# The end of an attention block in another order on the scalar, vector and GpSimd engines

## The diff under test

The residual of quarter 1 goes from a DVE addition to PE (iteration N-10). The statistics of quarter 1 move on DVE from iteration N-1 to N+2, and the projection of quarter 2 on PE from iteration N+3 to N+2. ACT copies the weights of steps N-2 and N-1 before the table load and the first square roots. The square roots of quarters 0 and 1 become one instruction, and so does their reciprocal, which DVE takes after the statistics of quarter 2; POOL computes their scale and shift and the outputs of quarter 0. SyncE stores quarter 1 first, then 0, then 3.

```diff
--- before.py
+++ after.py
@@ -859,16 +859,17 @@
     E_SLOTS = 3
     QUARTERS = 4
     LAST = QUARTERS - 1
+    EARLY = 2
     DVE_COPIES = N - s.B
     EW = s.TP
     VALUES_AFTER = range(HALF - 1, FIRST - 4, 4)
-    RESIDUAL_BESIDE = (N - 8,)
-    ADDED_LATE = 2
+    RESIDUAL_BESIDE = (N - 10, N - 8)
+    ADDED_LATE = 1
     WHOLE = s.H - 2
     COPIED_AFTER = (*range(2 * HALF_STEPS - 1, 2 * HALF_STEPS * WHOLE, 2 * HALF_STEPS), N - 11, N - 9, N - 3, N - 1)
     LAST_ADDED = tuple(range(WHOLE + 1, WHOLE + QUARTERS + 1))
-    MOMENTS_BESIDE = (N - 3, N - 1)
-    PROJECT_BESIDE = (N - 5, N - 3, N + 3)
+    MOMENTS_BESIDE = (N - 3, N + 2)
+    PROJECT_BESIDE = (N - 5, N - 3, N + 2)
     KEYS_OF = (PARTS, s.T - PARTS)
     OUT_ROWS = (((0, s.TT),), ((0, 112), (112, s.T - s.TT)))
     with ExitStack() as ctx:
@@ -929,6 +930,10 @@
         moments_done = sem("moments_done4")
         std_done = sem("std_done4")
         scale_step = sem("scale_step")
+        early_inverted = sem("early_inverted")
+        early_step = sem("early_step")
+        early_factors = sem("early_factors")
+        out_by_pool = sem("out_by_pool")
         out_by_dve = sem("out_by_dve")
         out_by_act = sem("out_by_act")
         out_stored = sem("out_stored")
@@ -1080,7 +1085,7 @@
             load_bd(HALVES - 2, 1)
             load_bd(HALVES - 1, 0)
             load_bd(HALVES - 1, 1)
-            for f, done, count in ((0, out_by_dve, 4), (1, out_by_act, 4), (LAST, out_by_dve, 8)):
+            for f, done, count in ((1, out_by_act, 4), (0, out_by_pool, 4), (LAST, out_by_dve, 4)):
                 sp.wait_ge(done, count)
                 store_output(sp, f)
             sp.wait_ge(out_stored, 16 * 2 * (len(OUT_ROWS[0]) + len(OUT_ROWS[1])))
@@ -1116,6 +1121,18 @@
                 pair, i = divmod(n + 3 * HALF_STEPS, 2 * s.B)
                 if 1 <= pair < s.H // 2 and i < s.PAIRS:
                     turn_queries(pair, i)
+
+            tiles = slice(0, 4 * EARLY)
+            pool.wait_ge(early_inverted, 1)
+            nc.gpsimd.tensor_tensor(shift[:, tiles], mv[:, tiles, 0], rstd[:, tiles], ALU.mult).then_inc(early_step, 1)
+            nc.gpsimd.tensor_scalar(scale[:, tiles], rstd[:, tiles], 1.0, None, ALU.add).then_inc(early_factors, 1)
+            pool.wait_ge(early_step, 1)
+            nc.gpsimd.tensor_scalar(shift[:, tiles], shift[:, tiles], -1.0, None, ALU.mult).then_inc(early_factors, 1)
+            pool.wait_ge(early_factors, 2)
+            a, batches = quarter(0)
+            for j in range(4):
+                nc.gpsimd.tensor_scalar(h_tiles[:, a, batches.start + j, :], result(0, j), scale[:, j:j + 1], shift[:, j:j + 1],
+                                        ALU.mult, ALU.add).then_inc(out_by_pool, 1)
 
         @block.tensor
         def _(pe):
@@ -1301,29 +1318,30 @@
                 if n - 3 >= DVE_COPIES:
                     copy_weights(nc.scalar.copy, act, n - 3, e_copied_by_act)
                 exps(n)
-            def deviation(f):
-                tiles = slice(4 * f, 4 * (f + 1))
-                act.wait_ge(moments_done, f + 1)
+            def deviation(f, end):
+                tiles = slice(4 * f, 4 * end)
+                act.wait_ge(moments_done, end)
                 nc.scalar.activation(std[:, tiles], mv[:, tiles, 1], ACT.Sqrt, bias=eps[0:s.TT, 0:1]).then_inc(std_done, 1)
 
             def outputs(f):
                 a, batches = quarter(f)
-                act.wait_ge(scale_step, 3 * (f + 1))
+                if f < EARLY:
+                    act.wait_ge(early_factors, 2)
+                else:
+                    act.wait_ge(scale_step, 3 * (f - EARLY + 1))
                 for j in range(4):
                     i = 4 * f + j
                     nc.scalar.activation(h_tiles[:, a, batches.start + j, :], result(f, j),
                                          ACT.Identity, bias=shift[:, i:i + 1], scale=scale[:, i:i + 1])\
                       .then_inc(out_by_act, 1)
 
-            copy_weights(nc.scalar.copy, act, N - 3, e_copied_by_act)
+            for n in range(N - 3, N):
+                copy_weights(nc.scalar.copy, act, n, e_copied_by_act)
             nc.scalar.activation(warm[:, :], eps[:, :], ACT.Sqrt)
-            for f in range(2):
-                deviation(f)
-            for n in range(N - 2, N):
-                copy_weights(nc.scalar.copy, act, n, e_copied_by_act)
+            deviation(0, EARLY)
             outputs(1)
-            for f in (2, LAST):
-                deviation(f)
+            for f in range(EARLY, QUARTERS):
+                deviation(f, f + 1)
             outputs(2)
             act.wait_ge(out_by_act, 8)
             store_output(act, 2)
@@ -1386,16 +1404,16 @@
             def factors(f):
 
                 tiles = slice(4 * f, 4 * (f + 1))
-                dve.wait_ge(std_done, f + 1)
+                dve.wait_ge(std_done, f - EARLY + 2)
                 nc.vector.reciprocal(rstd[:, tiles], std[:, tiles]).then_inc(scale_step, 1)
-                dve.wait_ge(scale_step, 3 * f + 1)
+                dve.wait_ge(scale_step, 3 * (f - EARLY) + 1)
                 nc.vector.scalar_tensor_tensor(shift[:, tiles], mv[:, tiles, 0], -1.0, rstd[:, tiles], ALU.mult, ALU.mult)\
                   .then_inc(scale_step, 1)
                 nc.vector.tensor_scalar(scale[:, tiles], rstd[:, tiles], 1.0, None, ALU.add).then_inc(scale_step, 1)
 
             def outputs(f):
                 a, batches = quarter(f)
-                dve.wait_ge(scale_step, 3 * (f + 1))
+                dve.wait_ge(scale_step, 3 * (f - EARLY + 1))
                 for j in range(4):
                     i = 4 * f + j
                     nc.vector.tensor_scalar(h_tiles[:, a, batches.start + j, :], result(f, j),
@@ -1438,14 +1456,11 @@
                     copy_weights(nc.vector.tensor_copy, dve, n - 3, e_copied)
                 if n in MOMENTS_BESIDE:
                     moments(MOMENTS_BESIDE.index(n))
-                if n == N + 1:
-                    factors(0)
-                    factors(1)
-                if n == N + 2:
-                    outputs(0)
-            for f in range(len(MOMENTS_BESIDE), QUARTERS):
-                moments(f)
-            for f in range(len(MOMENTS_BESIDE), QUARTERS):
+            moments(2)
+            dve.wait_ge(std_done, 1)
+            nc.vector.reciprocal(rstd[:, 0:4 * EARLY], std[:, 0:4 * EARLY]).then_inc(early_inverted, 1)
+            moments(LAST)
+            for f in range(EARLY, QUARTERS):
                 factors(f)
             outputs(LAST)
 
```

## What the kernel has to compute

```python
def _layernorm(x, axis=-1, eps=1e-05):
    m = jnp.mean(x, axis=axis, keepdims=True)
    v = jnp.var(x, axis=axis, keepdims=True)
    return (x - m) / jnp.sqrt(v + eps)
...
    scores = jnp.matmul(q_u, k.transpose(0, 1, 3, 2)) * scale + matrix_bd
    attn = jax.nn.softmax(scores.astype(jnp.float32), axis=-1).astype(x.dtype)
    out = jnp.matmul(attn, v)
    out = out.transpose(0, 2, 1, 3).reshape(B, T, Hh * d)
    return out @ Wo + bo
...
h = _L0_tok_ref(x, L0_tok_W, L0_tok_b, L0_tok_gamma, L0_tok_beta)
h = h + _L0_attn_ref(_layernorm(h, axis=-1), ...)
h = h + _L0_ffn_ref(_layernorm(h, axis=-1), ...)
```

## Baseline

| what | value |
|---|---|
| time, median of 3 runs | 306.01 us (305.94 to 306.12) |
| time of the profiled execution | 303.61 us |
| its span on the slowest core (core 1) | 301.8 us |
| spans of the 8 cores | 296.2 to 301.8 us |
| busy: PE, DVE, ACT, POOL | 90%, 72%, 55%, 35% of the span |
| POOL multiplication, 128x504 f32, L1114 | 1031 ns mean |
| ACT table load ahead of the square roots | 287.56, 1.28 us |
| DVE reciprocal, shift, scale of a quarter | 0.14 to 0.18 us each |
| DMA, mean over the span | 168 GB/s |

### Profiler output for the unedited kernel

One profiled execution on the slowest core, in us unless ns is written; L12 is line 12 of the kernel. 1 busy time (PEld: TensorE's weight loads), 2 busy tenths in 40 slices (PEclk: granted clock), 3 DMA queues, 4 the chain that ended last, 5 costly groups with the idle time before them and its releaser, 6 DMA issues.

```text
span 301.8 us, 5604 instructions; the slowest of 8 cores (296.2 to 301.8 us)
## 1 busy us (share of the span) xinstructions
PE 271.3 (90%) x1762; PEld 200.3 (66%) x1762; DVE 216.8 (72%) x599; ACT 166.4 (55%) x476; POOL 106.2 (35%) x129
## 2 busy tenths in 40 slices
PE   2999999999999999659698899999899998999980
PEld 2777978888888888534475566666566665666750
DVE  3669699999974003396728469979786879989864
ACT  2262740033030002359554899898989897957762
POOL 8300000004000000331190478547855594655510
PEclk9999999999999999987969579999999999999996
DMA  7980845151000000000479999999999999994013
GB/s 162 264 301 10 244 173 211 60 209 46 3 1 1 2 0 0 1 0 2 139 197 260 255 321 310 298 317 327 265 282 329 325 282 308 291 261 130 1 48 91
DMA packets 40949, 50.75 MB, mean 168 GB/s; under 512 B 2904, under 2 KB 38584, under 8 KB 39992
## 3 DMA queue, kind: packets, MB, share of 16 engines
q1 hardware_dynamic: 40396, 50.14, 56.1%
q10 hardware_dynamic: 524, 0.25, 0.4%
HBM read 28.35 MB, written 18.86 MB: 156 GB/s over the span
## 4 chain that ended last, share of the span: by engine, by line
PE 24%; DMA 8%; DVE 6%; ACT 5%; POOL 4%; issue 3%; SPq 0%; DVEq 0%; ACTq 0%; POOLq 0%
DMA bd<-scratch_scores 8%; PE e_p L1197 7%; PE o_p L1215 6%; PE s_p L1168 5%; ACT e_sb L1286 3%; POOL e_sb L1114 2%; PE raw_p L1152 2%; POOL q_rows L1099 1%; PE o_p L1184 1%; ACT raw_sb L1272 1%; DVE x_neg L1354 1%; PE raw_p L1134 1%; DVE q_stack L1417 1%; DVE y L1367 1%; PE raw_p L1237 1%
## 5 line engine op out<-in xcount | busy, mean ns | idle before, releaser
L1114 POOL TENSOR_TENSOR e_sb<-e_sb,inverse 128x504 f32<-128x504 f32 x64 | 65.7, 1031 | 51.6 <-DVE inverse L1343 51.5
L348 PE MATMUL gram_p<-x_parts 128*128 128x512 f32 (+1 forms) x312 | 77.7, 357 | 0.0
L1286 ACT ACTIVATE e_sb<-x_neg,neg_max 128x252 f32<-128x252 f32 x128 | 63.8, 504 | 14.2 <-DVE neg_max L1354 12.7
L348 PEld LDWEIGHTS gram_p<-x_parts 128*128 128x128 f32 x312 | 58.4, 188 | 10.6 <-issue 1.3
L1354 DVE CUSTOM_DVE_ANT_0 x_neg<-s_p,bd 128x252 f32<-128x252 f32 x128 | 48.1, 414 | 11.8 <-DMA bd<-scratch_scores 6.8
L1197 PE MATMUL e_p<-ident,e_sb 128*128 128x128 f32 x256 | 42.5, 290 | 3.9 <-DVE e_t L995 2.3
L995 DVE COPY e_t<-e_p 128x512 f32<-128x512 f32 x56 | 38.2, 683 | 9.0 <-PE o_p L1215 7.0
L351 PE MATMUL gram_p<-x_parts 128*128 128x512 f32 x104 | 41.1, 395 | 0.0
L1215 PE MATMUL o_p<-e_t,v_sb 128*32 128x128 f32 x512 | 40.7, 281 | 0.2 <-ACT e_t L995 0.2
L1272 ACT ACTIVATE raw_sb<-raw_p 128x272 f32<-128x272 f32 x110 | 37.1, 391 | 6.9 <-PE raw_p L1134 6.9
L1197 PEld LDWEIGHTS e_p<-ident,e_sb 128*128 128x128 f32 x256 | 28.8, 144 | 14.6 <-issue 5.6
(11 more groups left out here) (177 smaller groups left out, 346.4 us busy)
## 6 DMA issues: line engine op xcount, KB each, us to landing
scratch_scores<-raw_sb SPq DMA_DIRECT2D x32, 544.0 KB, 6.9
bd<-scratch_scores SPq DMA_DIRECT2D x32, 504.0 KB, 8.1
x_raw<-in_x_chunks SPq DMA_DIRECT2D x4, 1536.0 KB, 8.5
q_stack<-parts SPq DMA_DIRECT2D x18, 128.0 KB, 5.9
x_raw<-in_x_chunks SPq DMA_DIRECT2D x2, 768.0 KB, 9.6
x_raw<-in_x_chunks SPq DMA_DIRECT2D x1, 1280.0 KB, 12.6
x_in<-in_x_own SPq DMA_DIRECT2D x4, 256.0 KB, 8.9
p_stack<-pos_parts SPq DMA_DIRECT2D x24, 32.0 KB, 1.8
```

Of the source, the lines that this page charges most:

```text
L348: nc.tensor.matmul(gram_p[bank][:, 0:2 * lags * s.D], high, data[:, t + lag:t + lag + lags, :, :].rearrange("p t a c -> p (t a c)"), start ...
L1114: nc.gpsimd.tensor_tensor(data, data, inverse[:, n % E_SLOTS, :].unsqueeze(2).to_broadcast([s.TT, 2, s.T]), ALU.mult).then_inc(normed, 1)
L1286: nc.scalar.activation(e_sb[:, n % E_SLOTS, a, 0:s.T], x_neg[:, n % 2, a, :], ACT.Exp, scale=-1.0, bias=neg_max[:, n % 2, a:a + 1], accum_ ...
```

## Timing with the edit

The edit cost 1.4% of the run time.

| | kernel before | changed kernel |
|---|---|---|
| median, us | 306.06 (4 executions) | 310.45 (4 executions, 309.14 to 311.10) |
| ratio to the kernel before | 1 | 1.0139, 95% interval 1.0098 to 1.0181 |
| profiled execution, us | 303.61 | 309.14 |
| its spans, slowest core / mean of the 8 cores | 301.8 / 300.1 | 307.2 / 303.4 |

What follows compares the result with a forecast made beforehand. PE's chain of waits was taken to bound 270 to 286 us, and late factors and ACT's stream the tail: 1.05 + 2.1 + 0.2 = about 3.3 us slower, 309.3 us, range 306.8 to 310.6.

Steps and rivals of the forecast that it cites:

- second residual on the tensor engine: In the stretch from 270 to 286 us, where PE waits almost without a gap: quarter 1's residual adds a 1.05 us link.
- DVE's freed addition: Beside the PE chain: the DVE addition and statistics replaced or delayed give nothing back.
- The projection ahead of the last values: On PE before step N-1's values: takes back the 0.7 us gained by earlier weight copies; last DVE copy ends near 293.5.
- ACT writes quarter 1 at the end: ACT's quarter 1 outputs (1.50 us) precede the square roots of quarters 2 and 3, which end near 297.9.
- the tail: End of the kernel: outputs of quarter 3 begin 2.1 us later than 296.43, plus 0.2 for the stores.
- GpSimd's small operations: Two small dependent operations after the early reciprocal, 0.3 to 0.5 us each, giving the early factors near 295.8.
- The other way: Second residual falls into a PE gap and DVE bounds the tail: 304.7 us; faster by over 0.2% given 0.11.
- The allowance of 0.2 for four stores close together: At the end: stores of quarters 0 and 1 move next to the last two, costing some tenths; 0.2 us in the sum.

Runs made afterwards that it cites:

- the other five runs: Residual alone again; changed kernel without that residual, with reciprocal moved ahead, with projection moved back, and unchanged again: ratios 1.0047, 1.0146, 1.0071, 1.0067, 1.0111.

## Looking back

### Why the prediction was right, and where it was off

The main cause of the loss is the order of work at the end: the scalar engine (ACT) now writes quarter 1 at the very end, behind factors that come late, and with this order the stretch behind GpSimd's last multiplication takes 16.09 us and not 14.36, 1.73 more. The other part is a second residual on the tensor engine (PE), 1.05 us, in the nine steps ahead of that multiplication. Together they cost 2.8 us per core. The changed kernel was measured 4.4 us slower by the medians (ratio 1.0139) and, in a second comparison in which the kernel before took 303.8 us on average and not 306.0, 3.4 us slower (1.0111). The forecast was 3.3 us.

- **The second residual on the tensor engine is a full link of a chain that this engine bounds.** The forecast took 1.05 us from the one that was there. With it alone added to the kernel before, the nine steps that hold it took 18.45 us and not 17.40 in every core, and the time rose by a ratio of 1.0047. Right in kind and size. That DVE's freed addition would bring nothing held in the order of the kernel before (14.35 us behind the last multiplication, against 14.36), but not in the changed order: with the addition put back there and the second residual taken out, the nine steps were at 17.4 us again, but the stretch at the end took 16.49 us and not 16.09. So the residual on PE saves 0.4 of its 1.05 us there.
- **The projection ahead of the last values takes back what the earlier weight copies gain.** The copies did start 0.63 us earlier, and the last copy of values still started 0.32 us later. With this projection behind the last values again, the stretch behind the last multiplication took 15.63 us and not 16.1, 0.46 less. The forecast had the direction right, but the projection is only part of it: even with the values first, the last copy started just 0.14 us earlier than in the kernel before, because DVE has the statistics of quarter 1 ahead of it, which the change moved there. No run moved them back.
- **ACT writes quarter 1 at the end, ahead of the square roots of the last quarters.** Before, ACT did this in a gap, 3 us after the last multiplication; now it waits until DVE has taken statistics of quarter 2, the reciprocal of the first two quarters, and GpSimd three small operations. This is the largest part: with the reciprocal alone moved ahead of the statistics of quarter 2, 1.08 of the 1.73 us came back (15.01 us for the stretch against 14.36 before the change). The two single moves sum to 1.54 of the 1.73; they were not run together.
- **The mis-sized term is the tail: 2.1 + 0.2 us forecast, 1.73 measured.** GpSimd's small operations were estimated at 0.3 to 0.5 us each and took 0.21 to 0.25, three of them within 0.65 us. From the last multiplication to the end of the two square roots I had 10.55 us (297.9 - 287.35), and it took 10.05 (301.37 - 291.32): 0.14 of the 0.5 lies ahead of the end of the joined reciprocal of quarters 0 and 1, 0.17 in GpSimd's operations, 0.19 in ACT's outputs and square roots. The outputs of quarter 3 began 1.66 us later than before, and not 2.1. The other way, in which DVE bounds the end and the time falls to 304.7 us, did not come: DVE stood idle for 1.32 us, waiting for these square roots. The allowance of 0.2 for four stores close together was hardly needed: from DVE's last output to the end of the span the cores took 3.91 us before and 3.98 after, on average. The Trainium skill, page ScalarE: Activation LUTs, section "What ACT_TABLE_LOAD costs", puts the load at about 1283 ns; the trace agrees, 1.28 us in both kernels. The section adds a drain of about 1380 ns; here the next instruction of ACT followed the load at once (load 294.43 to 295.71, next at 295.72), so the measurement decides, and a load costs 1.3 us in this stream.
- **What the sum did not hold is the spread of the cores.** The time is that of the slowest core, and the two stretches give 2.8 us where the first comparison gave 4.4 and the second 3.4. In the profiled execution of the first comparison the slowest core (307.2 us) stood at 1.2 GHz for 6 us and lost some 2.4 us there (20.87 us against 18.45 in the nine steps), but the next one (305.7 us) did not. The kernel before had such a core as well, which did not end last. In the second comparison the mean over cores rose by just the 2.8 us, and the slowest core lay 3.05 us over the mean, against 2.6 before, which is not clear of the scatter. What made up the rest in the first comparison stays open: the mean of the cores over its four executions is 303.9 us, but that of the kernel before is known for one execution only (300.1). That the 3.3 us forecast came within 0.1 us of the second comparison is partly luck: its tail was 0.6 us too large (2.3 against 1.73), and that stood in for the spread it did not hold.
- **The outputs of quarter 0 by GpSimd were off the path**, as the forecast silently had them: 1.75 us, ended at 301.31, before DVE's last outputs began at 302.06. DVE took 1.11 us for the same four tiles before. The Trainium skill, GPSIMD Engine Reference, section 3 "Performance versus the Vector engine", has GpSimd 1.96 times slower for an addition of two tensors of 2048 columns; here, with one tensor of 128 columns at a time, it was 1.6 times.

### What to carry to other kernels

Work that an engine does in a gap is free, and joining it with later work (one square root, one reciprocal, one set of factors for two quarters) can put it at the very end: ask when the joined operation gets its last input, and what stands behind it in each engine's stream. An instruction that waits for another engine should not stand ahead of one whose input is ready, as the projection did here ahead of the last values. Where the slowest core decides, cut the span at marks that both kernels have and compare all cores; here 1 us showed there with a scatter of a few hundredths in most cores (18.44 to 18.47 us), and hardly in the times.

### What the hardware showed that was not expected

- The stretch behind GpSimd's last multiplication (step 63) depends on the core: in the changed kernel cores 1, 3, 5 and 7 took 16.17 to 16.29 us, cores 0, 2, 4 and 6 15.88 to 16.07, and the kernel before has the same order (14.45 to 14.51 against 14.18 to 14.32). The difference sits behind DVE's last output instruction, where only the store is left: from there to the end of the span the even cores took 3.72 to 3.87 us and the odd ones 4.00 to 4.07 before the change.
- Some cores run part of the last steps at the 1.2 GHz level (granted clock 0.50) while others with the same code do not: one core of eight before, one of eight after the change, two of eight with the residual alone in its first run (nine steps in 20.00 and 20.35 us), and none in the profiled executions of the other five runs.
